# An expert's rows turned on TensorE, and product widths taken from the counts

## What was changed

All experts' rows are now loaded as they lie, in tiles of 128 rows, into a ring of four buffers (`xrow`), and transposed on TensorE through two PSUM banks; ScalarE copies the even tiles to `xt`, VectorE the odd ones. The tiles of expert e + 1 are transposed between the product units of expert e. The rows of an expert are dealt to the two halves in turn (rows 0, 2, 4, ... of the first 512 to one, 1, 3, 5, ... to the other, the last 128 split in two), so that both halves are filled alike. From the counts of the routing VectorE computes, per expert, the number of columns of a half that can be filled and whether the third tile, which holds the rows from 512 on, has any row; TensorE loads both numbers into shape registers and its products take their widths from there. Two of the six spilled tiles of the residual are read back after the last transpose instead of during expert 1, since `xrow` stands in their place. The products of expert 0 begin after three transposed tiles instead of five.

```diff
+        self.xrow = put("xrow", [128, 4, D], BF16, rows)
...
+def tile_rows(st):
+    return ((0, 2), (256, 2), (512, 1), (1, 2), (257, 2))[st]
+def tile_cols(st):
+    return (0, 128, None, HALF, HALF + 128)[st]
+def table_tile(table, e, st):
+    row, step = tile_rows(st)
+    return bass.AP(table.tensor, (CAP * e + row) * D, [[step * D, 128], [1, D]])
+def turned_cols(k, e, st):
+    b, at = e % 2, tile_cols(st)
+    if at is None:
+        return ((k.xt[:, b, :, 256:HALF], 0, 64), (k.xt[:, b, :, HALF + 256:CAP], 64, 64))
+    return ((k.xt[:, b, :, at:at + 128], 0, 128),)
+TURNED_AT = [{1: 3, 3: 4, **{5 + 2 * i: 5 + i for i in range(NST)}}]
+TURNED_AT += [{2 + 3 * i: NST * e + NST + i for i in range(NST)} for e in range(1, NE - 1)] + [{}]
+def wait_turned(k, engine, n):
+    engine.wait_ge(k.turn_even, (n + 1) // 2)
+    if n > 1:
+        engine.wait_ge(k.turn_odd, n // 2)
 def tensor_experts(k):
     pe = k.nc.tensor
-    for st in range(NST):
-        pe.wait_ge(k.d_first[st], 16)
...
+    for n in range(3):
+        tensor_rows(k, pe, n)
+    pe.wait_ge(k.counts, 8)
+    filled, third = pe.shape_register(0), pe.shape_register(1)
+    n_half, n_third = pe.alloc_register("n_half"), pe.alloc_register("n_third")
     for e in range(NE):
         b = e % 2
-        if e:
-            pe.wait_ge(k.d_xt[b], 16 * ((e + 1) // 2))
+        pe.reg_load(n_half, k.cnt8[0:1, 16 + e:17 + e])
+        pe.move_shape([filled], [[(1, n_half)]])
         for h in range(2):
+            if e == 0:
+                wait_turned(k, pe, 5 if h else 3)
+            elif h == 0:
+                wait_turned(k, pe, NST * (e + 1))
             for g in range(FC):
...
-                        ins = pe.matmul(ps[:, 0:HALF], k.e1[b][:, g, at:at + 128],
-                                        k.xt[:, b, kc, HALF * h:HALF * h + HALF], start=(kc == 0), stop=(kc == FC - 1))
+                        x = k.xt[:, b, kc, HALF * h:HALF * h + HALF]
+                        if u < 3:
+                            ins = pe.matmul(ps[:, 0:HALF], k.e1[b][:, g, at:at + 128], x,
+                                            start=(kc == 0), stop=(kc == FC - 1))
+                        else:
+                            ins = pe.matmul(ps[:, 0:HALF].shape_from_register(filled), k.e1[b][:, g, at:at + 128],
+                                            x.shape_from_register(filled), start=(kc == 0), stop=(kc == FC - 1))
                 ins.then_inc(k.gated, 1)
+                if u % 16 in TURNED_AT[e]:
+                    if e:
+                        pe.wait_ge(k.out_left, NST * e)
+                        pe.wait_ge(k.out_right, NST * e)
+                    tensor_rows(k, pe, TURNED_AT[e][u % 16])
+        pe.reg_load(n_third, k.cnt8[0:1, 24 + e:25 + e])
+        pe.move_shape([third], [[(1, n_third)]])
         for st in range(NST):
...
+                    if st == 2:
+                        ins = pe.matmul(k.pob[nb][:].shape_from_register(third), rows, w2.shape_from_register(third),
+                                        start=(jc == 0), stop=(jc == FC - 1))
...
+def tensor_rows(k, pe, n):
+    pe.wait_ge(k.d_row[n % 4], 16 * (n // 4 + 1))
+    if n >= 2:
+        pe.wait_ge(k.turn_odd if n % 2 else k.turn_even, n // 2)
+    for kc in range(FC):
+        ins = pe.transpose(k.px[n % 2][:, 128 * kc:128 * kc + 128], k.xrow[:, n % 4, 128 * kc:128 * kc + 128], k.idb[:])
+    ins.then_inc(k.turned, 1)
...
+def scalar_rows(k, act, n):
+    act.wait_ge(k.turned, n + 1)
+    parts = turned_cols(k, *divmod(n, NST))
+    for out, at, cols in parts:
+        ins = act.activation(out, bass.AP(k.px[0], at, [[1024, 128], [128, FC], [1, cols]]), AF.Copy, bias=0.0, scale=1.0)
+    ins.then_inc(k.turn_even, 1)
...
+    n, cols, third = k.lgt[0:1, 0, :], k.lgt[0:1, 1, :], k.mk[0:1, 0, :]
...
+    v.tensor_scalar(cols, n, 0.5, 0.75, ALU.mult, ALU.add).then_inc(k.counts, 1)
+    v.tensor_scalar(third, n, -512.0, 512.0, ALU.add, ALU.mult).then_inc(k.counts, 1)
...
+    v.scalar_tensor_tensor(cols, n, -256.0, cols, ALU.add, ALU.max).then_inc(k.counts, 1)
...
+    v.tensor_scalar(k.cnt8[0:1, 24:32], third, 512.0, 1.0, ALU.min, ALU.max).then_inc(k.counts, 1)
...
+    v.tensor_scalar(k.cnt8[0:1, 16:24], cols, float(HALF), 1.0, ALU.min, ALU.max).then_inc(k.counts, 1)
...
-            v.tensor_mul(k.a[:, g, HALF * h:HALF * h + HALF], k.sg[:, u % 3, :], k.pgu[u % 3][1][:, 0:HALF]
-                         ).then_inc(k.acted, 1)
+            for at, c0, c1 in (((384, 0, 256), (HALF, 256, HALF)) if h else ((0, 0, HALF),)):
+                ins = v.tensor_mul(k.a[:, g, at:at + c1 - c0], k.sg[:, u % 3, c0:c1], k.pgu[u % 3][1][:, c0:c1])
+            ins.then_inc(k.acted, 1)
...
-            for t in range(SPILL):
+            for t in range(4):
+                g.dma_start(out=k.u(t), in_=spilled(k, t)).then_inc(k.d_back, 16)
+        if e == NE - 2:
+            g.wait_ge(k.turned, NST * NE)
+            for t in range(4, SPILL):
                 g.dma_start(out=k.u(t), in_=spilled(k, t)).then_inc(k.d_back, 16)
...
-    for st in range(NST):
-        sp.dma_start(out=first_row(k, st), in_=bass.AP(k.xs.tensor, 128 * st * D, [[D, 128], [1, D]])
-                     ).then_inc(k.d_first[st], 16)
+    for n in range(NST):
+        sync_rows(k, sp, n)
     for e in range(NE):
         if e + 1 < NE:
-            if e:
-                sp.wait_ge(k.gated, 16 * e)
-            sp.dma_start_transpose(out=k.xt[:, (e + 1) % 2, :, :], in_=bass.AP(
-                k.xs.tensor, (e + 1) * CAP * D, [[D, CAP], [1, D]])).then_inc(k.d_xt[(e + 1) % 2], 16)
+            for n in range(NST * (e + 1), NST * (e + 2)):
+                sync_rows(k, sp, n)
...
+def sync_rows(k, sp, n):
+    if n >= 4:
+        sp.wait_ge(k.turned, n - 3)
+    sp.dma_start(out=k.xrow[:, n % 4, :], in_=table_tile(k.xs, *divmod(n, NST))).then_inc(k.d_row[n % 4], 16)
```

More of the change, by code:

```diff
@@ L228, in memory @@
         self.rt8 = put("rt8", [128, 3, NE], F32)
-        self.cnt8 = put("cnt8", [128, 16], I32)
+        self.cnt8 = put("cnt8", [128, 32], I32)
         self.ovs = put("ovs", [128, 3, NT * 2], F32)
@@ L373, in semaphores @@
         self.counted = sem("counted")
-        self.first_turned = sem("first_turned")
+        self.turned = sem("turned")
         self.gated = sem("gated")
@@ L384, in semaphores @@
         self.second_weight = sem("second_weight")
-        self.first_even = sem("first_even")
+        self.turn_even = sem("turn_even")
         self.silued = sem("silued")
@@ L412, in semaphores @@
         self.split = sem("split")
-        self.first_odd = sem("first_odd")
+        self.turn_odd = sem("turn_odd")
         self.acted = sem("acted")
@@ L438, in semaphores @@
         self.d_e = [[sem(f"d_e{b}_{g}") for g in range(FC // 2 + 1)] for b in range(2)]
-        self.d_first = [sem(f"d_fr{i}") for i in range(NST)]
-        self.d_xt = [sem(f"d_xt{i}") for i in range(2)]
+        self.d_row = [sem(f"d_row{i}") for i in range(4)]
         self.d_os = [sem(f"d_os{i}") for i in range(3)]
@@ L617, in tensor_experts @@
                 pe.wait_ge(k.acted, 16 * e + 8)
-            if st == HALF // 128:
+                if e + 1 < NE:
+                    wait_turned(k, pe, NST * (e + 2))
+            if st == 2:
                 pe.wait_ge(k.acted, 16 * e + 16)
@@ L623, in tensor_experts @@
                 for jc in range(FC):
-                    ins = pe.matmul(k.pob[nb][:], k.a[:, jc, 128 * st:128 * st + 128],
-                                    k.e2[b][:, jc, 512 * nb:512 * nb + 512], start=(jc == 0), stop=(jc == FC - 1))
-                ins.then_inc(k.expert_out, 1)
-def first_row(k, st):
-    return bass.AP(k.a, 1024 * st, [[FC * CAP, 128], [1, D]])
+                    w2 = k.e2[b][:, jc, 512 * nb:512 * nb + 512]
+                    rows = k.a[:, jc, 128 * st:128 * st + 128]
+                    if st == 2:
+                        ins = pe.matmul(k.pob[nb][:].shape_from_register(third), rows, w2.shape_from_register(third),
+                                        start=(jc == 0), stop=(jc == FC - 1))
+                    else:
+                        ins = pe.matmul(k.pob[nb][:], rows, w2, start=(jc == 0), stop=(jc == FC - 1))
+                ins.then_inc(k.expert_out, 1)
+def tensor_rows(k, pe, n):
[5 more added lines that the diff above has]
+    ins.then_inc(k.turned, 1)
 def scalar_front(k):
@@ L697, in scalar_experts @@
     act = k.nc.scalar
[L698 to L701, removed]
+    scalar_rows(k, act, 0)
+    scalar_rows(k, act, 2)
     for e in range(NE):
@@ L708, in scalar_experts @@
                            ).then_inc(k.silued, 1)
+            n = TURNED_AT[e].get(u % 16, 1)
+            if n % 2 == 0:
+                scalar_rows(k, act, n)
         for n in range(NST * e, NST * e + NST):
@@ L743, in vector_front @@
     v.wait_ge(k.counted, 1)
-    v.tensor_copy(k.cnt8[0:1, 0:8], k.pl[0:1, 0:8]).then_inc(k.counts, 1)
+    n, cols, third = k.lgt[0:1, 0, :], k.lgt[0:1, 1, :], k.mk[0:1, 0, :]
```

(40 more changed lines are left out.)

## The computation

```python
x = _layernorm(x + attention_layer(x))          # B, S, D = 2, 8192, 1024
t = x.reshape(-1, D)
logits = t @ Wg.T + bg                          # 8 experts
topw, topi = top_k(softmax(logits), 2)
topw = topw / sum(topw)
for e in range(8):
    gate, up = split(t @ w1[e].T, 2)            # w1[e]: 2048 x 1024
    o = (silu(gate) * up) @ w2[e].T             # w2[e]: 1024 x 1024
    out += combine[:, e] * o                    # 0 where e was not chosen
x = _layernorm(x + out)
```

## Baseline

| | |
|---|---|
| time, median of 3 runs | 1275.86 us (1262.83 to 1378.68) |
| the profiled execution's own time | 1263.39 us |
| its span (slowest core; all cores 1243.3 to 1262.2) | 1262.2 us |
| mean granted TensorE clock of that core | 0.922 |
| TensorE matmul busy | 1035.4 us (82%) |
| VectorE busy | 496.1 us (39%) |
| ScalarE busy | 438.9 us (35%) |
| transfers issued by GpSimd (q0): share of 16 engines | 67.0% |
| transfers issued by SyncE (q1): share of 16 engines | 15.7% |
| first transfer of an expert's rows, last transfer of the seven transposing ones | 738.69 us, 1092.4 us |
| first and last gate and up products | 752.4 us, 1182.2 us |

### Profiler output for the unedited kernel

One profiled execution on the slowest core, in us unless ns is written; L12 is line 12 of the kernel. 1 busy time (PEld: TensorE's weight loads), 2 busy tenths in 40 slices (PEclk: granted clock), 3 DMA queues, 4 the chain that ended last, 5 costly groups with the idle time before them and its releaser, 6 DMA issues.

```text
span 1262.2 us, 20083 instructions; the slowest of 8 cores (1243.3 to 1262.2 us)
## 1 busy us (share of the span) xinstructions
PE 1035.4 (82%) x6947; PEld 562.2 (45%) x7040; DVE 496.1 (39%) x1138; ACT 438.9 (35%) x581; POOL 333.3 (26%) x516
## 2 busy tenths in 40 slices
PE   5766889968889889998999439993999999999810
PEld 2443434424444344444444227561756657565400
DVE  2463221736336654366316612220222222224775
ACT  5775640146651376613431111110111112121126
POOL 2231340414313343234431221110101011003664
PEclk9887999979899999999999759996999999999965
DMA  9997999999964999559948269998989889832437
GB/s 185 190 159 146 159 162 251 208 239 174 176 116 85 192 138 171 103 93 178 180 83 170 67 124 177 185 215 170 168 174 170 177 170 171 171 70 87 138 94 281
DMA packets 114379, 200.96 MB, mean 159 GB/s; under 512 B 45522, under 2 KB 53842, under 8 KB 112224
## 3 DMA queue, kind: packets, MB, share of 16 engines
q0 software_dynamic: 58768, 142.79, 67.0%
q1 hardware_dynamic: 55504, 56.79, 15.7%
HBM read 262.86 MB, written 40.89 MB: 241 GB/s over the span
## 4 chain that ended last, share of the span: by engine, by line
PE 52%; DMA 16%; issue 9%; DVE 8%; SPq 5%; POOL 4%; ACT 4%; another core or an unknown queue 1%; DVEq 0%; POOLq 0%; ACTq 0%
PE pr L501 13%; PE pg L610 9%; PE pu L610 9%; PE pob L624 9%; PE pr L517 6%; DMA w1s<-W1p 6%; SPq L1328 5%; DMA w2s<-W2p 3%; PE ps L477 2%; DMA kqp<-x0f 2%; PE pv L536 2%; DMA og<-os,rowi 1%; DMA x0s<-x 1%; POOL inv L1144 1%; ACT ep L662 1%
## 5 line engine op out<-in xcount | busy, mean ns | idle before, releaser
L501 PE MATMUL pr<-yt,w1s 128*128 128x512 bf16 x851 | 215.6, 396 | 38.2 <-DMA w1s<-W1p 21.8
L517 PE MATMUL pr<-w2s,h 128*128 128x512 bf16 x996 | 226.8, 381 | 2.8 <-DMA w2s<-W2p 0.9
L517 PEld LDWEIGHTS pr<-w2s,h 128*128 128x128 bf16 x1024 | 97.6, 98 | 116.6 <-issue 6.5
L501 PEld LDWEIGHTS pr<-yt,w1s 128*128 128x128 bf16 x888 | 81.6, 101 | 145.2 <-issue 69.8
L956 DVE TENSOR_TENSOR a<-sg,pu 128x320 bf16<-128x320 bf16 x128 | 62.3, 486 | 196.6 <-ACT sg L707 196.6
L707 ACT ACTIVATE sg<-pg 128x320 bf16<-128x320 f32 x128 | 55.9, 437 | 240.1 <-PE pu L610 240.1
L647 ACT ACTIVATE h<-pr,b1s 128x512 bf16<-128x512 f32 x128 | 87.7, 685 | 114.8 <-PE pr L501 114.8
L662 ACT ACTIVATE e<-ps,shiftc 128x1024 bf16<-128x1024 f32 x105 | 116.7, 1111 | 31.4 <-PE ps L477 30.2
L764 DVE TENSOR_TENSOR e<-e,msk 128x512 bf16<-128x512 bf16 (+1 forms) x105 | 38.7, 370 | 174.3 <-ACT e L662 174.2
L1162 POOL DMA_DIRECT2D w1s<-W1p x111 | 63.6, 574 | 138.6 <-PE pr L501 111.0
L624 PE MATMUL pob<-e2b,a 128*128 128x512 bf16 x312 | 70.8, 385 | 24.6 <-ACT osb L713 20.7
(11 more groups left out here) (138 smaller groups left out, 1252.7 us busy)
## 6 DMA issues: line engine op xcount, KB each, us to landing
w1s<-W1p POOLq DMA_DIRECT2D x111, 256.0 KB, 9.0
e1a<-w1tt POOLq DMA_DIRECT2D x32, 512.0 KB, 12.6
e1b<-w1tt POOLq DMA_DIRECT2D x32, 512.0 KB, 14.1
xs<-ub SPq DMA_DIRECT2D x4, 2560.0 KB, 52.8
os<-osb SPq DMA_DIRECT2D x40, 256.0 KB, 4.9
x0s<-x SPq DMA_DIRECT2D x18, 512.0 KB, 9.2
w2s<-W2p POOLq DMA_DIRECT2D x16, 512.0 KB, 20.4
x0s<-b POOLq DMA_DIRECT2D x16, 512.0 KB, 10.4
```

What stands on the lines that cost most here:

```text
L501: ins = pe.matmul(k.pr[q % 2][:], w1[:, 128 * kc:128 * kc + 128], k.yt[:, kc, :], start=(kc == 0), stop=(kc == FC - 1))
L517: ins = pe.matmul(k.pr[d % 2][:], k.h[:, jc, 128 * j:128 * j + 128], k.w2s[:, jc, 512 * nb:512 * nb + 512], start=(jc == 0), stop=(jc == 31))
```

## Measured

Run time went up by 3.4%.

The changed kernel took 1311.8 us, median of 4 runs (1305.1 to 1320.7). Against the kernel before it has a ratio of 1.034, 95% interval 1.020 to 1.048: slower, by an amount whose lower end is just at 2%, where 45 us less were forecast.

A forecast was written before the change was run, and what follows sets the result against it. TensorE was taken to set the expert stage's pace, DMA close behind. Gains of 31 (seven experts), 13 (stall) and 3 us (start) make 47, less 2 for transfers: 45 from 1263.4, so 1218 us, 8 in 10 between 1192 and 1248.

The forecast's parts named there:

- The cost of turning the rows: Expert stage: 40 added transposes per expert on TensorE, some 2.5 us at full clock, 3 us with the waits.
- The widths: Gate and up products at about 261 columns, not 320: 6.4 us gained per expert; second product's third tile near 1 us.
- The transfers running closer to their limit: DMA transfers, share already 0.94 in the expert stage: 2 us taken off the summed gain of 47 us.
- The stall after the second expert: Stores of finished rows held TensorE up to 20.7 us; without transposing transfers and with less read-back, 13 us come back.
- The start after three tiles: First products of the expert stage start after three tiles: 3 us gained.
- The last expert gains little: VectorE's row sums and the gathers pace the last expert, so 4.4 us is gained in 7 experts only: 31 us.
- Matmuls with a width from a register issue slower: Rival: 60 ns more on each of 2,048 products costs 123 us, time about 1310 us; any slower result given 0.12.

## Review

### Why the prediction was wrong

The main cause: the rows that TensorE transposes are asked for too late. In the changed kernel their loads stand in SyncE's queue behind the stores of the expert before the running one, so they go out about when the running expert's products begin, and the first tile is needed after three units, some 5 us in. On the DMA engines they meet 2 MB of weights, and the first tile lands 12.3 to 17.3 us after its issue. TensorE waited 69.9 us in six experts for this, and lost a little more at half clock after a wait (about 2 us in the third expert). With the loads moved ahead of the stores and nothing else changed, the kernel took 1247.3 us in place of 1311.8; with the loads left late but the weights held back until the first tile had landed, 1249.3 us.

The kernel before had shown what such a request costs. These are its transposing transfers of the fourth and fifth expert's rows, each issued within 2 us of the first product of the expert before (882.7 and 934.7 us):

```profile
884.23 16.58 SPq L1328 DMA_TRANSPOSE xt<-xs  x1
...
936.28 17.42 SPq L1328 DMA_TRANSPOSE xt<-xs  x1
```

They held the queue for some 17 us beside the weights, and nothing needed the rows until the running expert was done, 52 us after it began.

- **The cost of turning the rows, put at 3 us an expert "with the waits".** This is the step that failed. The transposes themselves were rightly sized at 2.5 us: the next products start some 0.45 us after each tile's eight, 2.2 us an expert. That left 0.5 us for the waits, and they came to 69.9 us in six experts, 11.7 us each. The estimate was taken from the start of the stage, where nothing else was on TensorE; when each load would be issued, and what would be in front of it, was not looked at. The change asks for its rows as the kernel before did, at the start of the running expert, but needs the first tile some 5 us after that start.
- **The widths, 6.4 us an expert in the products and 1 us in the second product.** The means were right on TensorE, and the end time got half or less of it. Eight products take 1.09 us in the fullest experts and 0.70 in the emptiest; the experts are far from alike, and experts 1 and 6 are filled to the full 320 columns, so that with their transposes they cost 54.3 us where nothing held them, in place of 52.0. Where transfers had room (loads ahead, half of the later weights of the second product left out), experts 2 to 6 took 238.4 us on core 0 against 260.2 before, which is the 4.4 us an expert that was forecast (4.1 by the medians of the eight cores). With all weights it was 255.3 on core 0, so that 17 of the 22 us were taken back, and by the medians 12 of 20. Over seven experts the widths brought 16 us on core 0, with the loads late or early, and 24 and 19 us in the median of the cores.
- **The transfers running closer to their limit, put at 2 us.** Too little: with the waits for rows gone the kernel still took 1247.3 us, 29 more than forecast. The DMA share was then 1.00 to 1.04 between 850 and 1000 us on the eight cores, and on the slowest core TensorE waited 21.7 us for finished rows to be copied out, the copies in turn waiting for stores. With half of the later weights of the second product left out it took 1237.2 us, and experts 2 to 6 took 12 us less in the median of the cores, so the transfers are part of these 29 us; how large a part is open. And with the widths alone, the transposing transfers kept, TensorE waited 102.7 us behind held-up stores on the slowest core, and nothing was gained.
- **The stall after the second expert, 13 us to be had back.** It was had back, and more where the loads do not wait: the step from expert 1 to expert 2 was 74.6 us on core 0 before, 65.9 in the changed kernel, which has a new wait of 7.4 us in it, and 55.7 us with the loads ahead. With the widths alone, transposing transfers and read-back as before, it stayed at 81.0 us; which of these two made the stall was not separated.
- **The start after three tiles, 3 us.** The first product came 2.6 us earlier on core 0 (752.47 and 749.84 us), but this start lies anywhere from 737.3 to 752.5 us on the eight cores of the kernel before and from 739.7 to 760.9 on those of the changed one, so nothing can be said of it.
- **The last expert gains little.** Right: on core 0, from its first product to the end took 119.3 us before and 118.8 after.
- **Matmuls with a width from a register issue slower: the strongest way to the other side.** It did not happen. Eight products at full width take 1.09 us, as fixed ones do, and narrower ones are quicker. Its price does not add up either: 123 us on top of the forecast 1218 is 1341 us, not 1310, so that the measured time, close to 1310, says nothing for it. The forecast sought the danger in the new instruction and not in the new order of a queue.

Together on core 0: start -2.6, seven experts 435.4 - 390.4 = +45.0, last expert and end -0.5, so 41.8 us more (the parts are rounded). The 45.0 are 69.9 of waits for rows, less 25 gained on balance elsewhere.

### What to carry to other kernels

When a transfer is replaced by another that must be there sooner, write down three times for it: when its queue can issue it, what else goes out then, and when it is first needed; the work it brings to an engine is often the smaller part. A queue that issues in order and carries both stores and loads ties the next loads to the last results; here one edit that moved the loads ahead of the stores was worth 64 us. And in a stage in which TensorE is full while the DMA share already stands at 0.94, as here, do not count the whole of what shorter products save: of some 20 us in five experts 12 were lost again as long as all the weights were transferred.

### What the runs showed of the hardware that was not expected

A transposing transfer of 1.3 MB held its queue for 16.6 to 18.8 us, and everything behind it, beside the weights in the kernel before (DMA share 0.91 to 0.95 between 861 and 1080 us), and landed 19.4 to 21.9 us after its start. With narrower products and nothing else changed one such transfer held it for 53.3 us and landed after 76.4, and on another core one held it for 79.3; what stretches it stays open. Plain row loads of 256 KB, five of which carry the same rows, landed after 10.2 us in the median on the slowest core with the loads ahead of the stores, though the DMA share stood at 1.00 there.

A wait of TensorE also empties the DMA engines afterwards, since the weights' buffers are released by its products. This is the DMA share of the third expert of the changed kernel, in 40 slices of 871 to 932 us:

```profile
DMA  9799999999993500000001899998999999999999
```

Zero for seven slices, 11 us: TensorE and the DMA engines lose time to the same wait, one after the other.
